# Seven blocks summed on VectorE and three scaled on ScalarE, in place of six and four

**Profile.** One profiled execution on the slowest core, in us unless ns is written; L12 is line 12 of the kernel. 1 busy time (PEld: TensorE's weight loads), 2 busy tenths in 40 slices (PEclk: granted clock), 3 DMA queues, 4 the chain that ended last, 5 costly groups with the idle time before them and its releaser, 6 DMA issues.

```text
span 1541.0 us, 26196 instructions
## 1 busy us (share of the span) xinstructions
PE 1404.6 (91%) x6072; PEld 1115.1 (72%) x6072; DVE 1190.1 (77%) x3473; ACT 872.7 (57%) x2805; POOL 1043.7 (68%) x958
## 2 busy tenths in 40 slices
PE   0199999999899988999899998999989999999998
PEld 0067777887678766887768876788767877788776
DVE  1089989679895889858897798967989589977980
ACT  1056756457563666546665475645856367745770
POOL 7658868766786748856588666876578675644560
PEclk9999999999999999999999999999999999999999
DMA  9421131111211121111221103111121112110000
GB/s 260 92 76 53 27 94 49 39 47 47 59 48 32 47 74 49 54 28 28 75 55 47 28 27 94 49 41 47 38 63 49 34 46 74 51 44 29 23 1 0
DMA packets 39903, 81.55 MB, mean 53 GB/s; under 512 B 10502, under 2 KB 19056, under 8 KB 39658
## 3 DMA queue, kind: packets, MB, share of 16 engines
q1 hardware_dynamic: 26824, 71.99, 14.9%
q0 software_dynamic: 9984, 2.58, 2.2%
q10 hardware_dynamic: 2928, 5.12, 1.4%
HBM read 74.54 MB, written 8.23 MB: 54 GB/s over the span
## 4 chain that ended last, share of the span: by engine, by line
PE 61%; DVE 9%; POOL 8%; issue 7%; DMA 6%; ACT 6%; SPq 2%; DVEq 0%; ACTq 0%; POOLq 0%
PE p_y L884 13%; PE p_y L887 12%; PE p_y L885 12%; PE p_top L782 10%; DVE sum_y L512 6%; POOL emb L376 4%; DMA ids_sb<-in_ids 3%; ACT scaled_y L604 3%; PE p_cross L768 3%; PE p_x L862 2%; PE p_x L863 2%; PE p_x L864 2%; DVE prod L463 2%; ACT x_diag L613 2%; DMA x_twice<-x0T 2%
## 5 line engine op out<-in xcount | busy, mean ns | idle before, releaser
L604 ACT ACTIVATE scaled_y<-p_y,x0R 128x128 f32<-128x128 f32 x2048 | 582.8, 374 | 383.2 <-PE p_y L887 313.1
L512 DVE SCALAR_TENSOR_TENSOR sum_y<-p_y,x0R,sum_y 128x128 f32<-128x128 f32 x2432 | 672.4, 340 | 114.6 <-PE p_y L887 113.5
L884 PE MATMUL p_y<-w_high,x_high 128*128 128x512 f32 (+1 forms) x1280 | 569.7, 445 | 52.8 <-ACT scaled_y L604 28.3
L887 PE MATMUL p_y<-w_high,x_low 128*128 128x512 f32 (+1 forms) x1280 | 506.4, 396 | 1.9 <-DMA emb<-in_tbl,ids_sb 1.9
L885 PE MATMUL p_y<-w_low,x_high 128*128 128x512 f32 (+1 forms) x1280 | 506.2, 395 | 0.0
L376 POOL DMA_INDIRECT emb<-in_tbl,ids_sb x312 | 317.5, 1017 | 95.0 <-issue 68.2
L884 PEld LDWEIGHTS p_y<-w_high,x_high 128*128 128x128 f32 x1280 | 247.3, 193 | 146.1 <-DVE sum_y L512 42.2
L887 PEld LDWEIGHTS p_y<-w_high,x_low 128*128 128x128 f32 x1280 | 245.6, 192 | 54.8 <-DMA emb<-in_tbl,ids_sb 2.3
L885 PEld LDWEIGHTS p_y<-w_low,x_high 128*128 128x128 f32 x1280 | 248.4, 194 | 50.1 <-issue 0.4
L386 POOL TENSOR_TENSOR scaled_y<-scaled_y 128x512 f32<-128x512 f32 x128 | 167.1, 1305 | 138.6 <-ACT scaled_y L604 137.3
L582 ACT ACTIVATE prod_high<-prod 117x512 fp32r<-117x512 f32 x224 | 143.5, 641 | 189.9 <-DVE prod L463 184.1
(11 more groups left out here) (58 smaller groups left out, 852.3 us busy)
## 6 DMA issues: line engine op xcount, KB each, us to landing
pair_b<-x_twice SPq DMA_DIRECT2D x64, 702.0 KB
pair_a<-x_twice SPq DMA_DIRECT2D x32, 234.0 KB
pair_b<-x_twice SPq DMA_DIRECT2D x32, 234.0 KB
emb<-in_tbl,ids_sb POOLq DMA_INDIRECT x312, 2.5
x_twice<-x0T ACTq DMA_DIRECT2D x32, 156.0 KB
f_fg<-in_L_rec_f SPq DMA_DIRECT2D x2, 760.5 KB
f_gf<-in_L_rec_f SPq DMA_DIRECT2D x2, 760.5 KB
wt<-in_W_top SPq DMA_DIRECT2D x1, 768.0 KB, 17.1
```

Source lines behind the costliest of these rows:

```text
L512: dve.scalar_tensor_tensor(sum_y[:, u % 2, i, :], p_y[k % YBANKS][:, i * P:(i + 1) * P], x0R[:, UG * g + u, f:f + 1], scaled_y[:, u % 2, 0 ...
L604: last = act.activation(scaled_y[:, u % 2, a, i, :], p_y[k % YBANKS][:, i * P:(i + 1) * P], ACT.Copy, scale=x0R[:, UG * g + u, BF * b + i: ...
L884: pe.matmul(bank, x1_high[:, g % 2, columns], high, start=True, stop=False)
L887: pe.matmul(bank, x1_low[:, g % 2, columns], high, start=False, stop=True).then_inc(y_ready, 1)
```

**Timings so far.**

| | before |
|---|---|
| median of 3 runs | 1537.74 us (1537.4 to 1537.91) |
| span of the profiled execution | 1541.0 us |
| TensorE busy | 1404.6 us (91%) |
| VectorE busy | 1190.1 us (77%) |
| GpSimd busy | 1043.7 us (68%) |
| ScalarE busy | 872.7 us (57%) |
| mean granted TensorE clock | 0.980 of full speed |

**Task.**

```python
e = jnp.stack([tbl_0[ids[:, 0]], ..., tbl_38[ids[:, 38]]], axis=1)   # (1024, 39, 16)
x0 = xk = e
for W in (f0, f1, f2):                                               # 128 outputs each
    z = jnp.einsum('bfd,bgd->bfgd', x0, xk).reshape(b, f * g, d)
    xk = jnp.einsum('bpd,pm->bmd', z, W)
    outs.append(xk)
z = jnp.sum(jnp.concatenate(outs, axis=1), axis=-1)                  # (1024, 384)
h = jnp.concatenate([z, dense_ctx], axis=1)
h = jnp.maximum(h @ W_top1 + b_top1, 0.0)
h = jnp.maximum(h @ W_top2 + b_top2, 0.0)
y = h @ W_top3
```

**Patch.** ScalarE takes the blocks 0, 3 and 6 of each unit in place of 0, 3, 5 and 7, and VectorE takes the other seven (1, 2, 4, 5, 7, 8, 9). Each full block is four instructions on either engine. GpSimd has one addition of 128x512 less for each unit, four joins in place of five.

```diff
     BF = 4
     BLOCKS = -(-F // BF)
-    BY_ACT = (0, 3, 5, 7)
+    BY_ACT = (0, 3, 6)
     BY_DVE = tuple(b for b in range(BLOCKS) if b not in BY_ACT)
     YBANKS = 5
...
     ACTS = len(BY_ACT)
     SUMS = F - BF * ACTS
-    JOINS = 5
+    JOINS = 4
...
                 pool.wait_ge(scaled, value(ACTS * n + 3))
                 pool.tensor_tensor(blocks[:, 1], blocks[:, 1], blocks[:, 2], ALU.add).then_inc(joined, 1)

-                pool.wait_ge(scaled, value(ACTS * n + 4))
+                pool.wait_ge(summed, value(SUMS * (n + 1)))
                 pool.wait_ge(joined, value(JOINS * n + 1))
-                pool.tensor_tensor(blocks[:, 1], blocks[:, 1], blocks[:, 3], ALU.add).then_inc(joined, 1)
-
-                pool.wait_ge(summed, value(SUMS * (n + 1)))
+                pool.tensor_tensor(blocks[:, 1], blocks[:, 1], sum_y[:, u % 2], ALU.add).then_inc(joined, 1)
                 pool.wait_ge(joined, value(JOINS * n + 2))
-                pool.tensor_tensor(blocks[:, 1], blocks[:, 1], sum_y[:, u % 2], ALU.add).then_inc(joined, 1)
-                pool.wait_ge(joined, value(JOINS * n + 3))
                 pool.tensor_tensor(blocks[:, 1, 0:2], blocks[:, 1, 0:2], blocks[:, 1, 2:4], ALU.add).then_inc(joined, 1)
                 if UG * g + u == GATHERS_FROM and has_second_next(c):

                     gather_waits(c + 2)
-                pool.wait_ge(joined, value(JOINS * n + 4))
+                pool.wait_ge(joined, value(JOINS * n + 3))
```

**Outcome.** The kernel now needs 2.5% more time.

| | before | after |
|---|---|---|
| median | 1537.83 us (1537.4 to 1538.71, 4 runs) | 1576.89 us (1575.74 to 1578.94, 4 runs) |
| ratio | | 1.0254, 95% interval 1.0239 to 1.0269 |
| span of the profiled execution | 1541.0 us | 1574.3 us |

The change makes the kernel 39 us slower by the medians.

A forecast was written before the change was run, and what follows sets the result against it. VectorE, almost full in stretches without layer 3, was taken as the bound: 16 to 18 stretches growing by 1.2 to 4.4 us give 20 to 80 us. Taking about 28 us, it predicted 1566 us, between 1538 and 1595.

The forecast's parts named there:

- Where it binds: Stretches without layer 3, VectorE nearly full: each grows by 1.2 to 4.4 us; with layer 3, 4 us fit into 17 idle.
- full stretches: Stretches without layer 3, TensorE busy 46.32 us and VectorE 46.77: 16 to 18 of them, about 800 to 900 us.
- One sum: On VectorE, one sum adds 0.276 us of busy time; 512 more sums add 141 us, 1.1 us a unit.
- VectorE's 448 layer-1 instructions: Slowed beside a busy GpSimd, they run shorter with fewer joins: 1 us taken off a full stretch's growth.
- what idle time could take in: In a full stretch, 3.2 us of waits: filled entirely, it grows by 1.2 us; if they all stay, by 4.4.
- The argument for the lower part of the range: Five banks let VectorE carry a few blocks of backlog into the stretch with layer 3: about 28 us slower.
- The rival: GpSimd's chain holds full stretches; joins end 1.42 us sooner, TensorE's ScalarE waits mostly go: about 1515 us; faster: chance 0.13.
- ScalarE off the path: ScalarE loses four activations a unit; as it is far from full, this relief is off the path.

**Why the prediction was right, and where it was too small.**

**The cause.** The kernel became 39 us slower (1537.8 to 1576.9) because VectorE got four more sums in each unit (one of 128 pieces of the batch) where it had no time left. With those four sums taken out again and all the rest of the change kept, the kernel took 1523.3 us; with four such sums added to the kernel before, and nothing else, 1610.1 us. In the kernel as changed, VectorE's busy time rose by 105.8 us, from 1190.1 to 1295.9, and its idle time fell by 72.5; the difference, 33.3 us, is what the two profiled executions lie apart. The granted TensorE clock is not behind it: it was 0.980 before and 0.986 after. A share of 77% busy looked like room, but of the 351 us idle 110 lay ahead of the first second-layer matmul and behind the last sum, and much of the rest beside layer 3, where TensorE set the pace (12.5 us of one such group's 48.6).

**Where it binds: held.** The prediction said that the stretches without layer 3 would grow and those with it would not. Read from the first matmul of each unit, on average over the second to seventh of the eight chunks: of a chunk's sixteen units, 3 to 7 (counted from 0), with layer 3 and the tower, kept their times to 0.01 us (17.5 us for the longest), while the other eleven grew by 3.8 us in 115.7. That is 1.6 us in 50, where the prediction had 1.2 to 4.4. In a group without layer 3 VectorE went from 35.73 us busy in 36.90 to 38.50 us in 38.50.

**The size: right in kind, too small.** The forecast was 28 us, out of a range of 20 to 80 us, for 16 to 18 full stretches of 50 us that grow by 1.2 to 4.4 us each. Two terms were near. One sum, a multiply and add of VectorE, adds 131.3/512 = 0.256 us of busy time, not 0.276. VectorE's 448 layer-1 instructions (products and low parts) gave back 21.0 us (392.2 to 371.2), where some 16 to 18 had been taken off. The term that was off is what idle time could take in: the forecast's net 124 us of work (141 less 17) for 28 us of growth means that 96 us would find a place, and 72.5 us did. That the forecast still came near is in part luck, as two errors met: the work grew by 18 us less than forecast (105.8), and idle time took in 24 us less. With 72.5 us taken in, the forecast's own 124 us would have made 52 us. The argument for the lower part of the range was that five PSUM banks let VectorE carry a backlog into the stretch with layer 3. For the first chunk that argument fails, as it has no layer 3 beside it, and VectorE was busy there for all of the 50 us from 100 to 150 us already before: it grew by 6.5 us (156.7 to 163.2), the six behind it by 3.8 on average, the last, up to the first matmul of its last unit, by 4.7.

**The rival: real, but smaller.** It had GpSimd's chain hold the full stretches, so that an addition (join) less would make the kernel faster, with most of TensorE's 28.3 us of waits for ScalarE gone. These waits fell only to 22.5 us, but the removed join was worth 17 us all the same: with an addition of the same shape put back the changed kernel took 1594.2 us. About half of that is VectorE's longer busy time (8.6 us in the traces, 6.9 of it in layer-1 instructions), half more idle time, as ScalarE waits 69.8 us instead of 45.9 for the end of the join. Against the 54 us of the sums (1576.9 less 1523.3) it is not enough.

**ScalarE off the path: held.** With four activations a unit put back on ScalarE the changed kernel took 1567.0 us, no more than without them. It had been busy for 57% of the span before, and the change only made it wait longer.

**What the prediction did not weigh: the places.** With ScalarE's three of a unit's ten blocks at the places 0, 4 and 7 the kernel took 1594.2 us, 17 more than at 0, 3 and 6. VectorE's layer-1 instructions took 12.1 us longer, and its first sums waited 21.1 us for GpSimd instead of 9.8.

**Why GpSimd's work lengthens VectorE's.** A layer-1 instruction of VectorE reads two tensors from SBUF, a sum reads one from PSUM and one from SBUF (and one factor for each partition). The kernel after, duration of one in ns (min/median/max):

```profile
L468 DVE TENSOR_TENSOR prod_low<-prod,prod_high x224: 668/680/2208, 76.1 to 1496.1; 117x512 fp32r<-117x512 f32 x112
```

```profile
L508 DVE SCALAR_TENSOR_TENSOR sum_y<-p_y,x0R,sum_y x2944: 329/336/354, 92.4 to 1535.4; 128x128 f32<-128x128 f32 x197
```

The sums keep their time, the low parts spread by a factor of three. One of the long ones in the kernel before, on GpSimd's timeline and on VectorE's (start, duration):

```profile
395.65 1.28 POOL L386 TENSOR_TENSOR scaled_y<-scaled_y 128x512 f32<-128x512 f32 x1
397.01 1.63 POOL L390 TENSOR_TENSOR scaled_y<-scaled_y 128x512 f32<-128x512 f32 x1
```

```profile
395.32 2.16 DVE L472 TENSOR_TENSOR prod_low<-prod,prod_high 117x512 fp32r<-117x512 f32 x1
```

It spans the whole of GpSimd's first addition and ends 0.47 us into the second. In the kernel before, 222 of the 448 layer-1 instructions take over 720 ns, and every one of them overlaps an addition on GpSimd; with one join less a unit, 111 take that long, and again all overlap one. Overlap alone does not lengthen them: 84 others before, and 161 after, meet an addition and stay below 720 ns. The Trainium skill has this on its page "GPSIMD Engine Reference", section "8. Key points": GpSimd "Shares its SBUF interfaces with VectorE — contention with DVE instructions in a 2-port perf mode or with two SBUF inputs". The traces agree: 668 to 2208 ns with two operands in SBUF, 329 to 354 ns with one. The closest match is the subtraction `x_low`, the same operation on 128x512 with one operand in PSUM, here in the kernel before; ten of its 32 overlap an addition, five for their whole length, and none is lengthened:

```profile
L478 DVE TENSOR_TENSOR x_low<-p_x,x_high x32: 676/681/693, 89.3 to 1469.3; 128x512 fp32r<-128x512 f32 x32
```

One of the two waits for the other as a whole, and it is not always VectorE. In the kernel after, 81 additions of 128x512 meet a single layer-1 instruction that meets no other addition. In 37 of these pairs the layer-1 instruction started during the addition: it ended 0.55 to 0.56 us after the addition's end, and the addition kept its 1.28 to 1.31 us. In 29 it started 0.15 to 0.45 us before: it kept its 0.67 to 0.69 us, and the addition took 1.39 to 1.68 us. In the last 15 it started up to 0.32 us before and still waited, 1.91 to 2.18 us long. Mostly, then, the one that starts first keeps its time.

What stays open: the 16 us between the kernel before with four sums added (1610.1) and the changed kernel with its join put back (1594.2) are in the length of the layer-1 instructions (406.9 and 378.1 us), but whether the places of the blocks alone make it was not tried.

**What to carry to other kernels.**

Judge an engine's room by the stretch in which it would take the work, and count only the idle time there: here 77% busy over the span was 97% in the group that mattered. When work moves between engines, price the receiver at its busy time per instruction and the giver at what its work did to others; a GpSimd addition can cost VectorE time without any semaphore between them. Keep the order of the work fixed when a balance of two engines is tried, since moving two blocks by one place changed as much as a whole join.

**What was not expected of the hardware.**

Work put back on an idle engine made the kernel faster: with 512 activations more on ScalarE it took 1567.0 in place of 1576.9 us, with VectorE's 448 layer-1 instructions 7.2 us shorter in all. Over the seven kernels, which all do the same layer-1 work, its time on VectorE lay between 364.0 and 406.9 us. My reading is that the timing of the engines against each other decides which of these instructions meet a GpSimd addition, and which of the two waits. With ScalarE's three blocks at other places, 138 of the 448 last over 720 ns in place of 111, which fits; with ScalarE's load put back it is 109, so that for this run the reading is argued and not shown.
